# Low-rank operands of 128 rows, a third activation slot, a reordered opening, and a last output cell in two token halves

**Profiler page.** How to read it: one execution, slowest core, us unless ns; L and a number is a source line. 1 busy time by engine, 2 the same in 40 slices (tenths; PEclk the granted TensorE clock), 3 DMA queues, 4 the chain that set the end, 5 groups by cost and what they waited for, 6 DMA issues and landing times.

```text
span 252.2 us, 2537 instructions
## 1 busy us (share of the span) xinstructions
PE 212.8 (84%) x872; PEld 165.7 (66%) x872; DVE 152.8 (61%) x254; ACT 94.3 (37%) x103; POOL 66.8 (26%) x41
## 2 busy tenths in 40 slices
PE   0850375956669999999999999999999999999991
PEld 0410244645558788878887888788878888888880
DVE  1998985989633856485568547854775578621111
ACT  3458454776404620461066016602650364000000
POOL 1388859688671000300120031004000300000000
PEclk9999996895958999999999999999999999999999
DMA  6939436865600125362003253430033330001453
GB/s 140 228 108 232 91 86 174 231 179 165 167 0 1 24 59 111 79 146 83 0 3 75 53 115 83 93 83 0 4 83 83 83 83 3 0 0 28 101 122 84
DMA packets 47036, 21.96 MB, mean 87 GB/s; under 512 B 37680, under 2 KB 45872, under 8 KB 47024
## 3 DMA queue, kind: packets, MB, share of 16 engines
q1 hardware_dynamic: 45792, 21.77, 36.9%
q10 hardware_dynamic: 1232, 0.04, 0.3%
HBM read 13.41 MB, written 8.39 MB: 86 GB/s over the span
## 4 chain that ended last, share of the span: by engine, by line
PE 70%; DVE 12%; DMA 6%; issue 4%; ACT 2%; SPq 2%; POOL 1%; ACTq 1%; DVEq 0%
PE acc L249 22%; PE acc L251 21%; PE acc L250 21%; DMA xraw<-in_x_dram 5%; DVE osb L425 5%; PE acc L233 2%; DVE v L443 2%; SPq L170 2%; PE acc L222 2%; PE acc L221 1%; ACT xh L285 1%; DMA logs<-in_L_cond_scale_log_dram 1%; DVE thr L413 1%; POOL xl L564 1%; DVE v L450 1%
## 5 line engine op out<-in xcount | busy, mean ns | idle before, releaser
L249 PE MATMUL acc<-xh,wh 128*128 128x512 f32 x256 | 105.9, 414 | 14.0 <-POOL xl L564 9.1
L250 PE MATMUL acc<-xl,wh 128*128 128x512 f32 x256 | 103.4, 404 | 0.0
L251 PE MATMUL acc<-xh,wl 128*128 128x512 f32 x256 | 103.3, 404 | 0.0
L443 DVE COPY_PREDICATED v<-masks,acc 128x512 f32<-128x512 int32 x112 | 74.0, 720 | 4.0 <-ACT masks L303 2.2
L249 PEld LDWEIGHTS acc<-xh,wh 128*128 128x128 f32 x256 | 50.2, 196 | 26.6 <-issue 13.7
L303 ACT ACTIVATE masks<-un,nthr 128x1024 f32<-128x1024 f32 x49 | 55.7, 1151 | 24.7 <-DVE v L443 23.7
L474 DVE STREAM_TRANSPOSE osb<-acc 128x512 f32<-128x512 f32 x32 | 22.9, 715 | 64.0 <-PE acc L251 60.4
L251 PEld LDWEIGHTS acc<-xh,wl 128*128 128x128 f32 x256 | 50.3, 197 | 11.1
L250 PEld LDWEIGHTS acc<-xl,wh 128*128 128x128 f32 x256 | 50.4, 197 | 10.0
L558 POOL TENSOR_TENSOR un<-un,rscale 128x1024 f32<-128x1024 f32 x7 | 13.3, 1897 | 109.0 <-DVE un L433 109.0
L564 POOL TENSOR_TENSOR xl<-osb,xh 128x1024 fp32r<-128x1024 f32 x16 | 37.8, 2373 | 11.3 <-ACT xh L285 11.3
(11 more groups left out here) (49 smaller groups left out, 48.1 us busy)
## 6 DMA issues: line engine op xcount, KB each, us to landing
xraw<-in_x_dram SPq DMA_DIRECT2D x64, 128.0 KB, 3.1
out_dram<-osb SPq DMA_DIRECT2D x64, 128.0 KB, 2.5
un<-in_L_cond_weight_dram SPq DMA_DIRECT2D x32, 128.0 KB, 3.4
un<-in_L_cond_lora_A_dram SPq DMA_DIRECT2D x2, 256.0 KB, 4.1
v<-in_L_cond_lora_B_dram SPq DMA_DIRECT2D x4, 64.0 KB, 2.6
logs<-in_L_cond_scale_log_dram ACTq DMA_DIRECT2D x4, 8.0 KB, 2.7
cb<-in_condB_codebook_dram ACTq DMA_DIRECT2D x1, 4.0 KB, 2.8
```

The costliest lines, as they stand in the source:

```text
L249: nc.tensor.matmul(acc[:, n % 2, :], wh[:, j % 2, k, :], xh[:, k, toks], start=k == 0, stop=False)
L250: nc.tensor.matmul(acc[:, n % 2, :], wh[:, j % 2, k, :], xl[:, k, toks], start=False, stop=False)
L251: last = nc.tensor.matmul(acc[:, n % 2, :], wl[:, j % 2, k, :], xh[:, k, toks], start=False, stop=k == KT - 1)
L443: nc.vector.copy_predicated(v_half(j, h), m.bitcast(I32), codes[:, k + 1, j, :, h].unsqueeze(2).unsqueeze(3) .to_broadcast([P, NA, KH, Q]) ...
```

**Starting point.**

| what | value |
| --- | --- |
| median of three runs | 253.22 us |
| profiled execution, its time / its span | 253.95 / 252.2 us |
| TensorE matmul busy | 212.8 us, 84% |
| VectorE, ScalarE, GpSimd busy | 152.8, 94.3, 66.8 us |
| TensorE in the chain that ended last | 70% of the span |
| TensorE idle just before the first matmul of a slice (L249), mostly released by the low parts (L564) | 14.0 us in all, 9.1 from L564 |
| low-part subtraction on GpSimd (L564) | 16 of 2373 ns |
| VectorE threshold step (L413) at 8.83 us, while GpSimd runs the subtraction on `at` (L575, 8.78 us to 11.12 us) | 2.32 us; its neighbours 0.15 us |
| last VectorE transpose of a tile (L425) starts | 66.56 us |
| last low part ends | 71.29 us |

**Task.**

```python
# x: (8, 256, 1024), 2048 tokens; weight (1024, 1024), groups of 128; lora_A (64, 1024), lora_B (1024, 64)
lora_delta = lora_B @ lora_A * (LORA_ALPHA / LORA_RANK)
cb = codebook / jnp.clip(jnp.max(jnp.abs(codebook)), 1e-08)
scale = jnp.exp(scale_log)
wg = (weight + lora_delta).reshape(O, I // GROUP, GROUP)
normalized = wg / scale
thresholds = (cb[:-1] + cb[1:]) * 0.5
idx = jnp.searchsorted(thresholds, normalized, side='left')
quantized = cb[idx]
w = jax.lax.stop_gradient(quantized - normalized) + normalized
w_eff = (w * scale).reshape(O, I) + lora_delta
out = x + x @ w_eff.T
```

**Change tried.** The low part of B gets 64 more rows, copied from a zero block of the identity, so that its matmul has 128 rows like the other. The activations go through three slots; the third is a part of the output buffer that is not yet used. On GpSimd the subtraction that makes the low part of A moves from the front to behind two low parts of tiles; it also releases the load of weight block 1. The order of transposes, masks and turned cells in the opening changes. The last cell is computed in two halves of 256 tokens in two accumulators (48 matmuls of 256 columns in place of 24 of 512); each half is turned and stored by itself, half of the partitions over SyncE's queue and half over ScalarE's.

```diff
+    XRING = 3
-        bl = sb("bl", [R, NJ, P], F32R)
+        bl = sb("bl", [2 * R, NJ, P], F32R)
...
+        def x_slot(n):
+            return (xraw[:, n % XRING, :, :] if n % XRING < 2 else
+                    osb[:, 1, :, :].rearrange("p t e -> p (t e)").rearrange("p (t i) -> p t i", t=NA))
...
+        def store_last(eng, half_no, quarters):
+            eng.wait_ge(s_evac, NC * NJ + half_no)
+            t = slice(TB // 2 * half_no, TB // 2 * (half_no + 1))
+            for q in quarters:
+                eng.dma_start(ot[NC - 1, NJ // PAIR - 1, q][:, t, :], osb[Q * q:Q * (q + 1), NC - 1, t, :]
+                              ).then_inc(s_last, 16)
...
             def load_x(n):
-                if n >= 2:
-                    sp.wait_ge(s_xT, n - 1)
+                if n >= XRING:
+                    sp.wait_ge(s_xT, n - XRING + 1)
                 for a in range(NA):
-                    sp.dma_start(xraw[Q * a:Q * (a + 1), n % 2, :, :], xt[n, a]).then_inc(s_x[n % 2], 16)
+                    sp.dma_start(x_slot(n)[Q * a:Q * (a + 1), :, :], xt[n, a]).then_inc(s_x[n % XRING], 16)
...
+            for n in range(2):
+                store_last(sp, n, (0, 1))
...
-                    last = nc.tensor.matmul(acc[:, bank, :], bl[:, j, :], at[0:R, cols], start=False, stop=True)
+                    last = nc.tensor.matmul(acc[:, bank, :], bl[:, j, :], at[:, cols], start=False, stop=True)
...
+            def last_cell(part):
+                n = NC * NJ - 1 + part
+                pe.wait_ge(s_evac, n - 1)
+                toks = slice(N * (NC - 1) + N // 2 * part, N * (NC - 1) + N // 2 * (part + 1))
+                dst, j = acc[:, n % 2, 0:N // 2], (NJ - 1) % 2
+                for k in range(KT):
+                    nc.tensor.matmul(dst, wh[:, j, k, :], xh[:, k, toks], start=k == 0, stop=False)
+                    nc.tensor.matmul(dst, wh[:, j, k, :], xl[:, k, toks], start=False, stop=False)
+                    last = nc.tensor.matmul(dst, wl[:, j, k, :], xh[:, k, toks], start=False, stop=k == KT - 1)
+                last.then_inc(s_main, 1)
...
 # ScalarE
+            act.wait_ge(s_const, 1)
+            nc.scalar.copy(bl[R:2 * R, :, :].rearrange("r j (n e) -> r (j n) e", e=R),
+                           ident[R:2 * R, 0:R].unsqueeze(1).to_broadcast([R, NJ * P // R, R])).then_inc(s_bl, 1)
             x_hi(0)
...
             w_hi(0, 1)
-            x_hi(7)
             for k in range(TH):
                 mask(1, k)
-                if k >= 1:
-                    x_hi(7 + k)
+                x_hi(7 + k)
...
+            for n in range(2):
+                store_last(act, n, (2, 3))
...
 # VectorE
             x_turn(6)
+            x_turn(7)
             w_lo(0, 1)
-            x_turn(7)
             for k in range(TH):
                 for h in range(2):
                     pick(1, k, h)
                 x_turn(8 + k)
                 if k == 3:
                     evacuate(0, 0)
-                if k == 5:
-                    evacuate(0, 1)
+            evacuate(0, 1)
+            x_turn(NX - 1)
             for h in range(2):
                 finish(1, h)
-            x_turn(NX - 1)
             evacuate(0, 2)
...
 # GpSimd
             pool.wait_ge(s_const, 1)
-            pool.wait_ge(s_ah, 1)
-            nc.gpsimd.tensor_tensor(at[R:2 * R, :], araw[R:2 * R, :], at[R:2 * R, :].bitcast(F32), ALU.subtract
-                                    ).then_inc(s_al, 1)
-            pool.wait_ge(s_al, 1)
...
             normalise_first(1, s_n)
-            for n in range(4):
+            for n in range(2):
+                x_lo(n)
+            pool.wait_ge(s_xl, 2)
+            pool.wait_ge(s_ah, 1)
+            nc.gpsimd.tensor_tensor(at[R:2 * R, :], araw[R:2 * R, :], at[R:2 * R, :].bitcast(F32), ALU.subtract
+                                    ).then_inc(s_al, 1)
+            pool.wait_ge(s_al, 1)
+            for n in range(2, 4):
                 x_lo(n)
```

More of the change, by code:

```diff
@@ L99, in cond_residual_kernel @@
         s_w = [sem(f"weight_loaded{n}") for n in range(2)]
-        s_x = [sem(f"x_loaded{n}") for n in range(2)]
+        s_x = [sem(f"x_loaded{n}") for n in range(XRING)]
         s_zero, s_const = sem("ident_zeroed"), sem("ident_ready")
@@ L112, in cond_residual_kernel @@
         s_main, s_evac = sem("cell_summed"), sem("cell_turned")
+        s_last = sem("last_halves_stored")
         s_out = [sem(f"chunk_stored{c}") for c in range(NC)]
@@ L193, in _ @@
                 if j % PAIR == PAIR - 1:
-                    for c in range(NC):
+                    for c in range(NC if j < NJ - 1 else NC - 1):
                         store(j, c)
+            for n in range(2):
+                store_last(sp, n, (0, 1))
             for c in range(NC):
-                sp.wait_ge(s_out[c], 16 * NA * (NJ // PAIR))
+                sp.wait_ge(s_out[c], 16 * NA * (NJ // PAIR - (c == NC - 1)))
+            sp.wait_ge(s_last, 16 * 2 * NA)
         @block.tensor
@@ L273, in _ @@
                             pe.wait_ge(s_al, 1)
-                            pe.wait_ge(s_bl, 1)
+                            pe.wait_ge(s_bl, 2)
                         low_rank(j + 2)
+            for part in range(2):
+                last_cell(part)
         @block.scalar
@@ L421, in x_turn @@
             def x_turn(n):
-                dve.wait_ge(s_x[n % 2], 16 * NA * (n // 2 + 1))
+                dve.wait_ge(s_x[n % XRING], 16 * NA * (n // XRING + 1))
                 if n >= 2:
                     dve.wait_ge(s_xl, n - 1)
-                nc.vector.transpose(xT(n), xraw[:, n % 2, :, :].rearrange("p t (k d) -> p k t d", d=Q)
+                nc.vector.transpose(xT(n), x_slot(n).rearrange("p t (k d) -> p k t d", d=Q)
                                     ).then_inc(s_xT, 1)
@@ L466, in evacuate @@
                 if n == 0:
-                    dve.wait_ge(s_bl, 1)
-                if j == 0 and c == 2:
-                    dve.wait_ge(s_xl, NX)
+                    dve.wait_ge(s_bl, 2)
+                if n == 1:
+                    dve.wait_ge(s_xT, NX - 1)
+                if n >= 2 and n < NC:
+                    dve.wait_ge(s_xl, NX - 3 + n)
                 if j >= PAIR and j % PAIR == 0:
@@ L475, in evacuate, with evacuate_last @@
                                     acc[:, n % 2, :].rearrange("p (t b) -> p t b", b=Q)).then_inc(s_evac, 1)
+            def evacuate_last(part):
+                n, e = NC * NJ - 1 + part, (NJ - 1) % PAIR
+                dve.wait_ge(s_main, n + 1)
+                if part == 0:
+                    dve.wait_ge(s_out[NC - 1], 16 * NA * (NJ // PAIR - 1))
+                nc.vector.transpose(osb[:, NC - 1, TB // 2 * part:TB // 2 * (part + 1), Q * e:Q * (e + 1)],
+                                    acc[:, n % 2, 0:N // 2].rearrange("p (t b) -> p t b", b=Q)).then_inc(s_evac, 1)
             for _ in zip_longest(exponential(), thresholds()):
@@ L536, in _ @@
                 else:
-                    for c in range(NC):
+                    for c in range(NC - 1):
                         evacuate(j, c)
+                    for part in range(2):
+                        evacuate_last(part)
         @block.gpsimd
@@ L588, in _ @@
             pool.wait_ge(s_delta, 2)
-            nc.gpsimd.tensor_tensor(bl[:, :, :], bfull[:, :, :], bh[0:R, :, :].bitcast(F32), ALU.subtract
-                                    ).then_inc(s_bl, 1)
-            pool.wait_ge(s_bl, 1)
+            nc.gpsimd.tensor_tensor(bl[0:R, :, :], bfull, bh[0:R, :, :].bitcast(F32), ALU.subtract).then_inc(s_bl, 1)
+            pool.wait_ge(s_bl, 2)
             x_lo(4)
```

**Predicted.** TensorE bounds the kernel from 77 to 247 us; before that it waits for GpSimd's low halves. Gains 6 + 4 + 1.3 - 0.3 = 11 us from 253.2 give 242.2 us, range 239.3 to 246.0.

**Effect.** Faster: a run takes 4.6% less time than it did.

The changed kernel took 242.36 us (median of 4 runs, 242.29 to 243.15) against 254.18 us for the kernel before in the same comparison: ratio 0.954, 95% interval 0.948 to 0.960. The profiled executions have spans of 240.6 and 252.2 us.

What follows compares the result with a forecast made beforehand.

Steps and rivals of the forecast that it cites:

- The opening: Opening, tiles 8 to 15: third slot hides VectorE's load wait, GpSimd then sets the pace at about 2.5 us a tile; gain 6 us.
- The last low part: End of the opening on GpSimd: the last low half was expected at about 65 us instead of 71.3.
- The step that failed: Opening: the third slot starts each load one tile earlier, which hides VectorE's 1.09 us wait at 63.90.
- The moved subtraction: GpSimd at the front: its own start barely earlier, since the subtraction gives it 2.3 us before tile 2.
- The low-rank operands: Low-rank stage on TensorE: 64-row matmuls and the one behind them lose 0.8 us per block, five blocks; gain 4.0 us.
- The last cell: Last cell on TensorE: 48 weight loads instead of 24, matmuls at about 0.12 us, 5.8 us instead of 5.5; loss 0.3.
- a way to a slower kernel: Last cell 9.6 us longer from fully showing weight loads, opening gains nothing: 257.3 us; chance of slower 0.02.
- The end: After the last cell: halves over two queues cut transpose 0.72 to about 0.4 and issuing 1.97 to 1.0; gain 1.3 us.

**Why the prediction came out right, and where its cause was wrong.**

The time was forecast at 242.2 us and measured at 242.36. The main cause of the gain is the end of the opening: the third slot and the new order together take away the gaps in GpSimd's work on tiles 8 to 15 (6.2 us of idle time before, 1.2 after). So the last cell of block 0 (the 24 matmuls of one output block on the last 512 tokens), which waits for the low part that GpSimd makes of the last tile, starts at 66.22 us instead of 71.44, and the point half a cell later is reached 6.15 us earlier. After that TensorE works without a break (busy for all of the 160 us from 70 to 230), so the lead goes to the end undiminished.

**The opening, forecast 6 us, measured 6.15 us: right in size, in part by luck, and wrong in cause.** The prediction put all of it on the third slot: the slot hides VectorE's wait for loads, and GpSimd then sets the pace. GpSimd does set it now, 2.5 us a tile as forecast. The last low part, forecast for about 65 us, ends at 66.07; that brings 5.2 us, and the clock, which the forecast left out, brings the rest (below). The step that failed is the one that credited the slot alone. The trace of the kernel before speaks against it already:

```profile
44.75 1.36 DVE L443 COPY_PREDICATED v<-masks,acc 128x512 f32<-128x512 int32 x2 [2.17 <-ACT masks L303]
48.39 4.79 POOL L564 TENSOR_TENSOR xl<-osb,xh 128x1024 fp32r<-128x1024 f32 x2 [2.27 <-ACT xh L285]
51.76 1.25 DVE L425 STREAM_TRANSPOSE osb<-xraw 128x1024 f32<-128x1024 f32 x1 [0.89 <-DMA xraw<-in_x_dram]
54.17 4.72 POOL L564 TENSOR_TENSOR xl<-osb,xh 128x1024 fp32r<-128x1024 f32 x2 [0.99 <-ACT xh L285]
...
65.75 0.29 DVE L455 TENSOR_TENSOR v<-v,ident 128x128 f32<-128x128 f32 x1
66.31 2.36 POOL L564 TENSOR_TENSOR xl<-osb,xh 128x1024 fp32r<-128x1024 f32 x1 [1.81 <-ACT xh L285]
68.95 2.34 POOL L564 TENSOR_TENSOR xl<-osb,xh 128x1024 fp32r<-128x1024 f32 x1 [0.28 <-ACT xh L285]
```

With 0.85 us at 59.74, GpSimd is idle for 6.2 us ahead of tiles 8 to 15, but VectorE's waits for their loads are only 0.89 and 1.09 us (at 51.76 and 63.90). The longest gap, 2.27 us, follows VectorE's wait of 2.17 us for the first mask, which the order sets. The runs show the same. With two slots and the new order the kernel took 248.9 us, 6.5 more than the changed kernel, and GpSimd was idle for 5.8 us ahead of tiles 8 to 15. With three slots and the old order it took 247.7 us, 5.4 more, and GpSimd was idle for 6.1 us. In these two the last cell of block 0 started at 72.06 and 70.98 us, close to the 71.44 of the kernel before. Each part alone leaves waits at their place: without the slot VectorE waits for loads (4.5 us ahead of these tiles, now that it is ready for them earlier), without the order the first mask and the last tile come late. Only together do they let GpSimd run nearly without a gap. I stepped the tiles through slot and order at once, which gave nearly the right sum, and gave the slot the whole credit.

**The order's part is mostly one line.** Putting back only "finish block 1's weights before the last tile is turned" took 245.84 us, 3.5 more than the changed kernel. VectorE's work there is 0.65 + 0.29 + 0.67 us by itself. But its middle instruction, the addition of the identity on the diagonal, started 0.26 us behind a subtraction on GpSimd and took 2.27 us, to the end of that subtraction. The prediction had no such term. The remaining 1.9 us weren't tested by themselves; in the trace with three slots and the old order GpSimd starts on tile 8 1.7 us later than in the changed kernel, behind the late mask.

**The moved subtraction.** The prediction said that moving the subtraction would make GpSimd's start barely earlier, and so it was: its first low part began at 16.53 us against 16.91, and the first matmul of a cell at 30.42 against 30.60. With the subtraction put back at the front, the profiled execution took 242.03 us and its last cell of block 0 started at 65.80 us. The other three runs of that kernel took 244.1 to 244.2 us, and why isn't shown.

**TensorE's clock gave a small extra that was not forecast.** The granted clock in both kernels, by stretch (us, TensorE busy, clock, DMA share, GB/s), first the kernel before, then after:

```profile
66.00:69.40 3.40, 1.38 (x9) 1.00 0.39 93
69.40:72.00 2.60, 0.56 (x2) 0.72 0.00 0
71.40:76.70 5.30, 5.26 (x13) 0.50 0.00 0
```

```profile
66.00:69.40 3.40, 3.19 (x8) 0.50 0.02 5
69.40:72.00 2.60, 2.60 (x15) 1.00 0.00 0
```

In both, the half cell behind the wait begins at half clock, the 1.2 of the two levels 1.2 and 2.4 GHz, after TensorE had been idle for 4.06 us before and 1.63 us after. It took 5.25 us before (71.44 to 76.69) and 4.32 after (66.22 to 70.54). So 5.2 of the 6.15 us are the earlier start and 0.9 the earlier return to full clock; another 0.3 us falls in the next stretch, where the kernel before did its weight turn in 0.69 us still at the low clock and the changed kernel in 0.35. Why it came back sooner no run here isolates.

**The low-rank operands, forecast 4.0 us: right.** Where weights of 64 and 128 rows alternate, each matmul takes 0.43 us instead of 0.23. With only the 64 rows put back the kernel took 246.28 us, 3.9 us more, against 5 blocks with 4 such matmuls of 0.2 us each; its trace is 4.00 us longer in the stretch that holds these blocks.

**The last cell, forecast a loss of 0.3 us, measured 0.31.** The prediction also named a way to a slower kernel, in which each of the cell's 48 weight loads shows in full and the opening gains nothing (its sum took 1.5 us for the end where the forecast took 1.3). It didn't come: matmuls of 256 columns start 0.12 us apart although each load has a record of 0.19 us, so by the records loads run beside the matmuls and overlap each other. The Trainium skill, TensorE: Matmul & The Clock Gate, section LDWEIGHTS (loading the stationary operand), puts a load's time in ns at its columns over 1.2, by which 128 columns are about 0.107 us (an estimate from that page). The trace agrees in that a matmul with its load takes no more than 0.12 us, but the record of one load is longer than the estimate, 0.19 us.

**The end, forecast 1.3 us, measured 1.45.** From the last cell's turning to the end 3.69 us are left of 5.14.

**What to carry to other kernels.**

When a stage passes tiles through several engines, remove its waits in thought one by one: a deeper ring and a better order can each be worth much less alone, while the other's wait remains, than together (here 3.3 and 2.1 us alone, 8.6 together, each with the moved subtraction, against a kernel with two slots, the old order and the subtraction at the front), and a sum that takes both at once doesn't say which one pays. Put what feeds the engine that sets the pace ahead of work that can wait, above all ahead of an instruction that can be held up by that engine. Look at matmuls of unlike row counts side by side: 64 extra rows of zeros saved 0.2 us at each switch.

**What the runs showed of the hardware.**

An addition on VectorE with both inputs in SBUF waits for a running subtraction on GpSimd to end. The addition of 128x128 took 0.29 us in the kernel before, where GpSimd was idle, and 2.27 us where it started 0.26 us behind a subtraction; a threshold step of one column took 2.32 us in the kernel before, beside a GpSimd subtraction from 8.78 to 11.12 us, against 0.15 us for its neighbours. The transposes and the picks, which read one SBUF tensor or take one input from PSUM, kept their 1.25 and about 0.7 us beside the same subtractions. The Trainium skill, SBUF — State Buffer, section SBUF: two separate sides, says the same: the two engines share one pair of ports, which an instruction holds to its end, and a VectorE instruction with two SBUF inputs needs it against a GpSimd instruction that reads SBUF. The traces agree: in the run that turns the last tile after finishing block 1's weights, the held addition ends at 63.76 us, the subtraction at 63.62 us.
